# A graph layer on eight cores: the distance mask by two matmuls over all rows, the last layer in eight 64x32 tiles

## What was changed

The mask of a unit is written by two matmuls of 128x128 weights, one for each bank, instead of four of 64x64. The last layer of a strip uses weights of 48x32 in place of 112x64 (two images side by side, with zeros): for every image and for even and odd windows one matmul, eight in all. Those of windows with even numbers in the strip go to bank 0, the others to bank 1, and VectorE adds them to the residual in two instructions. The last strip's two parts are treated alike, its second part now also in banks 0 and 1. The weights of the last layer take one copy less to prepare.

```diff
-                nc.gpsimd.tensor_tensor(f2[:, 0].rearrange("p i c -> p (i c)"), P("fc2"), P("s2_row"), ALU.mult
-                                        ).then_inc(s["edge_set"], 1)
-                pool.wait_ge(s["edge_set"], 6)
+                nc.gpsimd.tensor_tensor(f2[:, :], P("fc2"), P("s2_row"), ALU.mult)
+                pool.wait_ge(s["edge_set"], 5)
                 for i in range(2):
-                    nc.gpsimd.tensor_copy(ws[:, 1, i, 0:O], ws[:, 0, 1 - i, 0:O])
-                    last = nc.gpsimd.tensor_copy(f2[:, 1, i, :], f2[:, 0, 1 - i, :])
+                    last = nc.gpsimd.tensor_copy(ws[:, 1, i, 0:O], ws[:, 0, 1 - i, 0:O])
...
-            def final(st, bk):
-
-                dve.wait_ge(s["fc2_mm"], st + 1)
-                at = slice(L * st, L * st + L)
-                nc.vector.scalar_tensor_tensor(x1[:, at], bank[:, bk, 0:L], c2[:, 0:1], x1[:, at],
-                                               ALU.add, ALU.add).then_inc(s["fin_done"], 1)
...
+            def final(st, a, b, count):
+
+                dve.wait_ge(s["fc2_mm"], count)
+                x = x1[:, L * st:L * st + L].rearrange("p (w i) -> p w i", i=NN)
+                for first in range(a, a + 2):
+                    layer = bank[:, D_BANK[first % 2], 0:L].rearrange("p (w i) -> p w i", i=NN)
+                    last = nc.vector.scalar_tensor_tensor(x[:, first:b:2, :], layer[:, first:b:2, :], c2[:, 0:1],
+                                                          x[:, first:b:2, :], ALU.add, ALU.add)
+                last.then_inc(s["fin_done"], 1)
...
-            final_of_last(MISC, 0, NN * EARLY, 0)
+            final(LAST, 0, EARLY, LAST + 1)
             best(NU - 1, 0)
             best(NU - 1, 1)
-            final_of_last(LAST_BANK, NN * EARLY, L, 1)
+            final(LAST, EARLY, NSTRIP, LAST + 2)
...
-            def last_layer(st, bk, a, b):
-
-                for q in range(2):
-                    for odd in range(2):
-                        first = a + (NSTRIP * st + a + odd) % 2
-                        if first >= b:
-                            continue
-                        to = bank[64 * q:64 * q + 64, bk, 0:L].rearrange("p (w i) -> p w i", i=NN)
-                        last = mm(to[:, first:b:2, :], f2[0:GR, odd].rearrange("p i c -> p (i c)"),
-                                  og[0:GR, q, NSTRIP * st + first:NSTRIP * st + b:2, :],
-                                  start=odd == 0 or b - a == 1, stop=True, skip_group_check=True)
+            def last_layer(st, a, b):
+
+                for first in range(a, a + 2):
+                    for g in range(IMGS):
+                        rows = slice(NN * ((NSTRIP * st + first + g) % 2), NN * ((NSTRIP * st + first + g) % 2) + O)
+                        to = bank[32 * g:32 * g + 32, D_BANK[first % 2], 0:L].rearrange("p (w i) -> p w i", i=NN)
+                        last = mm(to[:, first:b:2, :], f2[rows, :],
+                                  og[rows, g // 2, NSTRIP * st + first:NSTRIP * st + b:2, :],
+                                  start=True, stop=True, skip_group_check=True)
                 last.then_inc(s["fc2_mm"], 1)
...
-                for i in range(2):
-                    r = slice(NN * i, NN * i + NN)
-                    for q in range(2):
-                        mm(bank[r, D_BANK[q], 0:V * NN], identb[r, r],
-                           negb[r, 0:V, :].rearrange("p u i -> p (u i)"), start=True, stop=False,
-                           skip_group_check=True)
+                for q in range(2):
+                    mm(bank[:, D_BANK[q], 0:V * NN], identb[:, :], negb[:, 0:V, :].rearrange("p u i -> p (u i)"),
+                       start=True, stop=False, skip_group_check=True)
                 last = dist_part(n)
...
```

More of the change, by code:

```diff
@@ L51 @@
 MISC = 0
-LAST_BANK = 1
 SELF_AT = 2 * O
@@ L60 @@
                   ("edge_p", 2 * O), ("own_a", O), ("own_b", O), ("own_t", O), ("es", O),
-                  ("self_a", 2 * O), ("self_t", 2 * O), ("fc2", 64), ("s2_row", 64), ("s2", 1), ("b2f", 1), ("t2", 1)):
+                  ("self_a", 2 * O), ("self_t", 2 * O), ("fc2", 32), ("s2_row", 32), ("s2", 1), ("b2f", 1), ("t2", 1)):
     COLS[_name] = (_at, _n)
@@ L173, in build @@
         ws = sb("ws", [128, 2, 2, 64])
-        f2 = sb("f2", [128, 2, 2, 32])
+        f2 = sb("f2", [128, 32])
         c2 = sb("c2", [128, 1])
@@ L631, in prepare @@
                 if op == "fc2":
-                    final(st, bank_of(op, st))
+                    final(st, 0, NSTRIP, st + 1)
             def top8(n):
@@ L835, in fc2 @@
                 pe.wait_ge(s["og_done"], 2 * (last_unit(st) + 1))
-                last_layer(st, bk, 0, NSTRIP)
+                last_layer(st, 0, NSTRIP)
             def prepare(op, st):
@@ L1003, in _ @@
                     pe.wait_ge(s["og_done"], 2 * (n - 1))
-                    last_layer(LAST, MISC, 0, EARLY)
+                    last_layer(LAST, 0, EARLY)
                 own(n)
@@ L1016, in _ @@
             pe.wait_ge(s["og_done"], 2 * NU)
-            last_layer(LAST, LAST_BANK, EARLY, NSTRIP)
+            last_layer(LAST, EARLY, NSTRIP)
 def kernel(**inputs):
@@ L1063 @@
     for k in range(2):
-        P("fc2")[64 * k:64 * k + O, 32 * k:32 * k + C] = a["L1_conv_fc2_w"].T
-        P("s2_row")[:, 32 * k:32 * k + C] = a["L1_conv_fc2_s"].reshape(1, C)
+        P("fc2")[64 * k:64 * k + O, 0:C] = a["L1_conv_fc2_w"].T
+    P("s2_row")[:, 0:C] = a["L1_conv_fc2_s"].reshape(1, C)
     w = a["L0_conv_conv_w"].reshape(C, KS, KS)
```

## The program it belongs to

```python
y = affine(conv1x1(x, fc1_w, fc1_b), fc1_s, fc1_t)          # 24 channels
nodes = windows of 8x8: (windows, 64, 24)
xn = nodes / max(norm(nodes), 1e-12)
dist = sq - 2 * einsum('bnc,bmc->bnm', xn, xn) + sq^T
idx = top_k(-dist, 9)
h = gelu(affine(concat([x_i, x_j - x_i]) @ ew^T + eb, es, et))   # 48 channels, 9 neighbours
h = max(h, over the neighbours)
y = affine(conv1x1(h, fc2_w, fc2_b), fc2_s, fc2_t)           # back to 24 channels
return y + x
```

## The kernel as it stood

| what | value |
|---|---|
| median of 3 runs | 199.31 us (198.83 to 200.64) |
| profiled execution: its own time / span of its slowest core | 199.23 / 197.4 us |
| granted TensorE clock, mean of the cores | 0.964 to 0.993 |
| PE (TensorE matmul) busy | 175.4 us, 89% of the span |
| DVE (VectorE) busy | 146.8 us, 74% |
| ACT (ScalarE) busy | 116.9 us, 59% |
| chain that ended last | PE 56%, DMA 24%, DVE 8%, ACT 5% |

### Its profile

The page is one execution under the profiler, slowest core; times in us unless marked ns, Lnnn a source line. Parts: engine busy times, 40 slices in busy tenths (PEclk is TensorE's granted clock), DMA queues, the critical chain, the costliest instruction groups (busy, mean ns, idle before and its releaser), DMA issues.

```text
span 197.4 us, 6383 instructions; the slowest of 8 cores (192.9 to 197.4 us)
## 1 busy us (share of the span) xinstructions
PE 175.4 (89%) x2534; PEld 100.0 (51%) x2534; DVE 146.8 (74%) x440; ACT 116.9 (59%) x218; POOL 55.7 (28%) x70
## 2 busy tenths in 40 slices
PE   1559998999978999999989999999999799999781
PEld 1459753455544564555536455555564444545340
DVE  0305975453751598999898989999897999998873
ACT  3002366686663668766776876667855566666651
POOL 8303840075630043434300812704042300000000
PEclk9999999999995799999999999999999999999998
DMA  5999700000044432444445444443345446453411
GB/s 140 266 315 318 284 0 3 0 0 5 7 108 108 99 83 51 125 95 104 111 108 158 108 113 110 109 109 104 71 101 111 110 111 154 111 151 87 123 55 46
DMA packets 13213, 21.57 MB, mean 109 GB/s; under 512 B 7744, under 2 KB 8896, under 8 KB 12928
## 3 DMA queue, kind: packets, MB, share of 16 engines
q1 hardware_dynamic: 13184, 21.17, 40.9%
HBM read 19.36 MB, written 1.81 MB: 107 GB/s over the span
## 4 chain that ended last, share of the span: by engine, by line
PE 56%; DMA 24%; DVE 8%; ACT 5%; issue 4%; SPq 2%; ACTq 0%; DVEq 0%
PE bank L948 10%; DMA idx_d<-idx 9%; DMA idxb<-idx_d 9%; PE bank L934 9%; DMA cw<-in_conv 5%; PE bank L727 5%; PE bank L746 5%; DVE idx L645 3%; PE bank L959 3%; PE bank L815 3%; PE bank L791 3%; PE bank L868 3%; PE bank L757 3%; PE bank L797 3%; PE bank L922 2%
## 5 line engine op out<-in xcount | busy, mean ns | idle before, releaser
L948 PE MATMUL bank<-hot,pb 64*64 64x512 bf16 x588 | 43.3, 383 | 0.7 <-PE bank L934 0.4
L343 POOL TENSOR_TENSOR rn<-nv,mhalf 112x16 f32<-112x16 f32 x7 | 21.9, 3128 | 54.4 <-DVE hsq L609 54.4
L663 DVE TENSOR_REDUCE cw<-cv 112x128 f32<-112x1152 f32 (+1 forms) x26 | 32.5, 1294 | 0.7 <-ACT cv L487 0.7
L487 ACT ACTIVATE cv<-bank 112x1024 f32<-112x1024 f32 (+1 forms) x26 | 25.8, 993 | 10.9 <-PE bank L948 10.0
L663 DVE TENSOR_REDUCE cw<-ge 112x128 f32<-112x1152 f32 x24 | 31.1, 1339 | 0.0
L934 PE MATMUL bank<-yb,wo 32*64 32x512 f32 x392 | 28.7, 632 | 1.4 <-ACT cv L487 1.0
L487 ACT ACTIVATE ge<-bank 112x1024 f32<-112x1024 f32 x24 | 24.5, 1026 | 9.1 <-PE bank L948 8.0
L654 DVE TENSOR_SCALAR hot<-idxb,par 128x2048 bf16<-128x2048 uint16 (+1 forms) x25 | 19.4, 777 | 11.3 <-DMA idxb<-idx_d 11.1
L948 PEld LDWEIGHTS bank<-hot,pb 64*64 64x64 bf16 x588 | 17.9, 106 | 8.0 <-issue 2.3
L727 PE MATMUL bank<-cw 113*64 113x98 f32 x192 | 13.1, 317 | 9.2 <-DMA cw<-in_conv 9.2
L638 DVE MAX8 t<-bank 128x8 f32<-128x64 f32 x98 | 15.3, 218 | 7.6 <-PE bank L868 7.1
(11 more groups left out here) (97 smaller groups left out, 246.2 us busy)
## 6 DMA issues: line engine op xcount, KB each, us to landing
idxb<-idx_d SPq DMA_DIRECT2D x49, 256.0 KB, 4.0
xr<-in_xres SPq DMA_DIRECT2D x1, 1568.0 KB, 19.7
cw<-in_conv SPq DMA_DIRECT2D x4, 352.0 KB, 10.1
cw<-in_conv SPq DMA_DIRECT2D x1, 1408.0 KB, 10.6
cw<-in_conv SPq DMA_DIRECT2D x2, 704.0 KB, 13.1
out<-x SPq DMA_DIRECT2D x6, 224.0 KB, 4.4
par<-in_params SPq DMA_DIRECT2D x1, 473.0 KB, 16.3
idx_d<-idx SPq DMA_DIRECT2D x24, 8.0 KB, 3.1
```

Of the source, the lines that this page charges most:

```text
L343: nc.gpsimd.tensor_tensor(rn[:, :], nv[:, :], mhalf[0:KP, :], ALU.pow).then_inc(s["rn_done"], 1)
L487: nc.scalar.activation(ge[n % 2][0:GR, q, 0:V * NN, 0:NB], bank[0:GR, EB + 2 * q:EB + 2 * q + V, :].rearrange("p v (i k) -> p (v i) k", k=NB),
L663: nc.vector.tensor_reduce(og[0:GR, q, 2 * n:2 * n + V, :].rearrange("p w i -> p (w i)"), ge[n % 2][0:GR, q, 0:V * NN, :], AX, ALU.max).the ...
L948: last = mm(bank[half:half + NN, EB + 2 * q + v, :], pb[rows, n % NPB, part, q, i, :], hot[rows, n % 2, i, :, q, :], start=False, stop=par ...
```

## Measured

New time over old: 1.0062, so slower.

| what | before | after |
|---|---|---|
| median of 21 runs each | 200.43 us (198.72 to 203.62) | 201.66 us (199.35 to 203.7) |
| ratio after to before, 95% interval | | 1.0062 (1.0032 to 1.0091) |
| profiled execution: its own time / span of its slowest core | 199.23 / 197.4 us | 202.29 / 200.4 us |
| granted TensorE clock, by core | 0.964 to 0.993 | 0.971 to 0.999 |
| PE busy | 175.4 us | 175.1 us |

The kernel became 0.6% slower, about 1.2 us. What is compared are stretches within a unit, which repeat from unit to unit and core to core within a few hundredths of a microsecond.

The account below looks back on a forecast made before the run. TensorE, VectorE and the indices' trip through DRAM were taken to bound the kernel together. VectorE's additions 0.6, plus 0.1 at the end, minus 0.4 from gelu gave +0.3 us: 199.6 us, range 197.8 to 201.8.

Parts of the forecast that it names:

- the mask was counted as nothing: Each unit's mask: 0.30 us of matmuls, only 0.11 us on the chain; half as many instructions over the same columns change nothing.
- The strongest way to slower: All-row mask matmul can't overlap the 64-row gather: up to 0.19 us lost in 22 units, all VectorE's 1.3 us; 202.8 us.
- the last layer's saving on TensorE: Per strip, eight smaller matmuls save 0.3 to 0.4 us of 0.98, but TensorE then waits for VectorE's addition to the residual.
- VectorE's two additions: Adding the last layer to the residual costs 0.22 us more per strip, 1.3 us over six; half counted, 0.6 us.
- the end of the span: Last strip: additions 0.36 + 0.30 us instead of 0.42, (+0.24), against perhaps 0.1 us off 0.56 us of matmuls; summed as +0.1.
- 0.4 us back through an earlier gelu: After the shorter last layer the gelu starts earlier, giving back perhaps 0.4 us in all.

## Review

### Why the time went up by 0.6%

The main cause is the mask. Two matmuls over all 128 rows replaced four of 64x64, and the distances became 0.11 us later in each unit that holds no last layer: with the mask alone changed the kernel took 1.0107 (1.0003 to 1.0211) and 1.0101 (1.0032 to 1.0171) of the time before on two chips, and the whole change took 1.0062 (1.0032 to 1.0091). With the last layers alone changed it took 1.0108 (1.0008 to 1.0208) on the first chip and 1.0003 (0.9942 to 1.0063) on the second, so the last layers' part stays open; the trace shows 0.13 us in each of five units, 0.65 us or 0.3%.

The traces part the two halves where the times do not. From one unit's self term to the next, the median unit without a last layer took 5.23 us before, 5.34 us with the mask alone on either chip and with the whole change, and 5.23 us with the last layers alone on either chip. The median unit with a last layer took 5.43 us before and 5.55 us with the last layers alone. The means of units also hold the waits for the indices' transfers; they differ from profile to profile by as much or more, and so does the span of a whole profile.

The forecast was 199.6 us, 0.3 us above the 199.31 measured till then, with a range of 197.8 to 201.8; the time was 201.66 us where the kernel before, run beside it, took 200.43. So the kernel before had itself come out 1.1 us above its earlier median, and the change was worth 1.2 us where 0.3 was forecast: the side was right, the size was not, and the time lies inside the range, by 0.14 us, though not by the terms of the sum. The mask is the term that was furthest off.

**The step that failed: the mask was counted as nothing.** The forecast said that half as many matmuls over the same columns would cost the same, since the four showed only 0.11 us on the chain of waits. That row was small because the rest of the mask's 0.30 us lay under the gather's tail: the weights loaded 0.43 us and the mask began 0.65 us after the gather's start, and the profile has the gather end at 0.84 us. With the matmuls over all rows, weights and mask both began at 0.77 us only, and the distances at 0.99 instead of 0.88 us. It falls on 17 of the 22 units that compute distances in the loop (in the other five the mask waits for VectorE's addition anyway, and with the mask alone changed those units began their distances at 1.07 instead of 1.09 us). 17 times 0.11 us are 1.9 us if all of it comes out. That lateness reaches the end was shown by making it larger: with the second mask put behind the first bank's distances, the distances were complete 0.47 us later in each unit than with the mask alone, and the time rose by a further 7.7 us, three quarters of 22 times 0.47. Three quarters of 1.9 us are 1.4 us (an estimate, as the share need not be the same for so small a lateness), against 2.0 and 2.2 us by the two ratios with the mask alone.

The Trainium skill, in "TensorEngine Tiling (Array Packing)" under Key Properties, states that a change of the tiling mode drains TensorE, while a change of tile does not. This case's trace agrees for the passage from 64x64 tiles to the whole array: the mask began 0.77 us after the gather's start in place of 0.65 us.

**The strongest way to slower was named and was the one that came.** It said that a matmul over all rows cannot overlap the 64-row gather before it, priced at up to 0.19 us in each of 22 units, and 202.8 us with all of VectorE's extra time. The mechanism is the measured one; its price was 0.11 us in 17 units, 1.9 us, near the 2.1 us that half of 0.19 us in 22 units makes, while VectorE's part was smaller than it said. It should have been in the sum, at some share, and not only beside it.

**Right: the last layer's saving on TensorE does not come out.** The forecast said that TensorE would save 0.3 to 0.4 us per strip and wait for VectorE's addition just behind it. In the unit shown the matmuls went from 0.98 to 0.64 us, and TensorE now waits 0.49 us in the same unit. The addition, not the layer, sets when the distances begin.

**Too large: VectorE's two additions.** The forecast added the durations of two instructions and came to 0.22 us more per strip. They took 0.80 us from the first start to the last end against 0.67: 0.13 us, because the second starts before the first has ended (475 and 408 ns add up to 0.88 us). It counted half of its 1.3 us over six strips, 0.6 us; five units with 0.13 us also make 0.65 us, so that term came out near by a step too large and a share too small. At the end of the span the forecast had 0.24 us more of additions and 0.1 us less of matmuls; it was 0.13 us more and 0.14 us less. With the two additions alone put into the kernel before, the ratio was 1.0031 (0.9978 to 1.0084), in line with 0.13 us in five units but not to be told from nothing.

**Not found: 0.4 us back through an earlier gelu.** The gather of such a unit does start 0.34 us earlier after the shorter layer, but the unit's end, the next unit's self term, comes 2.79 us after it instead of 2.33, so this part of TensorE's work ends 0.12 us later, not earlier. No run isolates what ScalarE's earlier start gives.

The mask term that was missing (1.4 us by the estimate above) and the return of 0.4 us that did not show both made the forecast too low; the end of the span, counted at 0.1 us and found neutral, made it a little too high. The lateness read from the traces, 1.9 us for the mask and 0.6 us for the last layers, is 2.5 us, twice the 1.2 us measured (0.6 to 1.8 by the interval); so part of it does not come out, and no run shows which part.

### What to carry to other kernels

A short row on the chain of waits may be short because the instruction's weight load and start lie under its neighbour; before replacing it by "fewer, larger" matmuls, look where its weights load in relation to the matmul before it. Between tiled matmuls, one over all rows began later here than a tiled one did, by 0.13 us behind a gather that was still running and by nothing behind one that was through, so its place in the order decides what it costs. And where two engines arrive at the same time, a cut on one of them only turns into a wait for the other: look for the tie in the timeline before counting the saving.

### What the runs showed of the hardware that was not expected

Two bf16 matmuls of 128x128 weights and 128 columns take as long from start to successor as four of 64x64 (0.22 and 0.23 us), and their weight loads are no longer than those of 64x64 (98 against 106 ns each); only their start is later, by 0.13 us behind a gather in 64x64 tiles (medians 0.774 and 0.645 us after its start).

Sixteen f32 instructions in 64x32 tiles that go to two banks take 0.64 us where eight in 112x64 took 0.98, for the same output.

The distances of two of the four images in eight instructions take 0.45 us, those of all four in sixteen 0.46 us. Each image has its own 32 rows and half of the columns, so two tiles work in the first case and four in the second, with four instructions each in both; that the time goes by the instructions per tile fits this, but no run varied it alone.

Two additions on VectorE one behind the other overlap by 0.08 us (0.80 us for 475 and 408 ns).
